# Moving the layer-norm scales of a selective scan from ScalarE to GpSimd and VectorE, with a shifted plan of slots

### What does this kernel compute?

```python
def _layernorm(x, axis=-1, eps=1e-05):
    m = jnp.mean(x, axis=axis, keepdims=True)
    v = jnp.var(x, axis=axis, keepdims=True)
    return (x - m) / jnp.sqrt(v + eps)

# D = 1024 channels, N = 16 states, K = 4 taps, R = 32, L = 256 steps, per batch of 8
proj = hidden_states @ in_proj_w
x, z = jnp.split(proj, 2, axis=-1)                 # each (L, 1024)
...
xc = jax.nn.silu(conv(x, conv_w) + conv_b)         # causal, 4 taps
ssm_p = jnp.einsum('bdl,ed->ble', xc, x_proj_w)    # 32 + 16 + 16 rows
dt_r, Bm, Cm = (rmsnorm(part) for part in ...)
dt = jax.nn.softplus(dt_proj(dt_r) + dt_bias)
def step(h, inp):
    x_t, dt_t, B_t, C_t = inp
    dA = jnp.exp(dt_t[..., None] * A)
    dBx = dt_t[..., None] * B_t[:, None, :] * x_t[..., None]
    h = dA * h + dBx
    y = jnp.einsum('bdn,bn->bd', h, C_t)
    return (h, y)
...
y = (ys + D_param * xc) * jax.nn.silu(z)
return jnp.einsum('bdl,hd->blh', y, out_proj_w)
x = x + _layernorm(_L1_attn_ref(_layernorm(x, axis=-1), ...), axis=-1)
```

### What was edited?

1/sqrt(variance + epsilon) is a power on GpSimd in place of Ln and Exp on ScalarE. VectorE adds epsilon ahead of it and forms the shift (minus mean times scale) behind it; ScalarE only applies scale and shift. So each of the three norms of a batch (one of the input, for two tiles of tokens, two of the output) goes from VectorE to GpSimd, back to VectorE and then to ScalarE. In the plan of slots the square of the B/C/dt rows and their mean, the apply and the first z projection come one slot earlier (on ScalarE the square is now one slot behind and not two), the end of the second output projection one slot later, and in slot 21 `dt` comes behind the ssm products on TensorE. The sort that put `dt` last on ScalarE is gone, so that the softplus of a slot runs ahead of the copy of x or z.

```diff
--- before.py
+++ after.py
@@ -809,9 +809,9 @@
         13: [("dt", 5), ("x", 2), ("y", 2)], 14: [("conv_first", 2)], 15: [("conv", 2)],
         16: [("x_first", 3)], 17: [("dt", 6), ("x", 3), ("y", 3)], 18: [("conv_first", 3)],
         19: [("conv", 3)], 20: [("out_part", 4)],
-        21: [("dt", 7), ("ssm_first", 0), ("ssm", 0), ("y", 4)], 22: [("out_part", 5)],
-        23: [("ssm_mean", 0), ("out_part", 6)], 24: [("out", 1)],
-        25: [("ssm_apply", 0), ("z_first", 0), ("z", 0), ("y", 5)], 26: [("dt", 8), ("z_first", 1)], 27: [("z", 1)],
+        21: [("ssm_first", 0), ("ssm", 0), ("dt", 7), ("y", 4)], 22: [("ssm_mean", 0), ("out_part", 5)],
+        23: [("out_part", 6)], 24: [("ssm_apply", 0), ("z_first", 0)],
+        25: [("z", 0), ("out", 1), ("y", 5)], 26: [("dt", 8), ("z_first", 1)], 27: [("z", 1)],
         28: [("z_first", 2)], 29: [("dt", 9), ("z", 2), ("y", 6), ("out_scale", 1)],
         30: [("z_first", 3), ("z", 3), ("out_apply", 1)], 31: [("out_store", 0)],
     }
@@ -819,18 +819,14 @@
 
 
     AHEAD = {"pool": 3, "act": 2, "dve": 0, "pe": 0, "sp": 0}
-    BEHIND = {"act": {"turn": 1, "x": 1, "z": 1, "conv": 1, "ssm": 2, "ssm_mean": 1, "dt": 1},
-              "dve": {"out": 2}, "pool": {"dt": 1}, "pe": {}, "sp": {}}
+    BEHIND = {"act": {"turn": 1, "x": 1, "z": 1, "conv": 1, "ssm": 1, "ssm_mean": 1, "dt": 1},
+              "dve": {"out": 2}, "pool": {"out": 3, "dt": 1}, "pe": {}, "sp": {}}
     assert DC == 8 and TC == 2 and N % G == 0
     TASKS = {engine: [[] for _ in range(SLOTS)] for engine in AHEAD}
     for engine, behind in BEHIND.items():
         for slot, planned in PLAN.items():
             for name, n in planned:
                 TASKS[engine][slot + behind.get(name, 0)].append((name, n))
-
-
-    for tasks in TASKS["act"]:
-        tasks.sort(key=lambda task: task[0] == "dt")
 
     front = [task for slot in range(SLOTS) for task in PLAN.get(slot, [])
              if task[0] in ("turn", "x", "conv", "z", "ssm", "ssm_mean")]
@@ -869,7 +865,7 @@
     D_skip = sb("D_skip", [P, DC])
     rows_w = sb("norm_w", [RBC, 2])
     ident = sb("ident", [P, P])
-    ln_eps = sb("ln_eps", [P, 2])
+    minus_half = sb("minus_half", [P, TC])
     group_mean = sb("group_mean", [RBC, RBC])
     x_in = sb("x_in", [P, TC, H])
     xnT = sb("xnT", [P, HC, L])
@@ -877,11 +873,12 @@
     rms = sb("rms", [RBC, L])
     stat6 = sb("stat6", [P, 6])
     mean_var = sb("mean_var", [P, TC, 2])
+    var_eps = sb("var_eps", [P, TC])
     rstd = sb("rstd", [P, TC])
     shift = sb("shift", [P, TC])
     out_stats = sb("out_stats", [P, 8])
     norm_w, rms_eps = rows_w[:, 0:1], rows_w[:, 1:2]
-    out_mean_var = out_stats[:, 0:2]
+    out_mean_var, out_var_eps = out_stats[:, 0:2], out_stats[:, 2:3]
     out_rstd, out_shift = out_stats[:, 3:4], out_stats[:, 4:5]
     front_bank = ctx.enter_context(nc.psum_tensor("c_front", [P, 512], F32))
     back_bank = ctx.enter_context(nc.psum_tensor("c_back", [P, 512], F32))
@@ -894,7 +891,7 @@
     rows_stored = sem("rows_stored")
     B_loaded, C_loaded = ([sem(f"{name}_loaded{g}") for g in range(G)] for name in "BC")
     A_ready = sem("A_ready")
-    stats_x, scales_x, xn_ready = sem("stats_x"), sem("scales_x"), sem("xn_ready")
+    var_x, rstd_x, xn_ready = sem("var_x"), sem("rstd_x"), sem("xn_ready")
     front_done, front_read = sem("front_done"), sem("front_read")
     diag_ready = sem("diag_ready")
     z_ready = sem("z_ready")
@@ -905,7 +902,8 @@
     scanned, weighed, summed = sem("scanned"), sem("weighed"), sem("summed")
     y_skip, y_ready = sem("y_skip"), sem("y_ready")
     out_done, out_read, y_used = sem("out_done"), sem("out_read"), sem("y_used")
-    stats_out, scales_out, out_normed = sem("stats_out"), sem("scales_out"), sem("out_normed")
+    var_out, rstd_out = sem("var_out"), sem("rstd_out")
+    shift_x, shift_out, out_normed = sem("shift_x"), sem("shift_out"), sem("out_normed")
     x_ready = sem("x_ready")
     dve_order = sem("dve_order")
     pace = sem("pace")
@@ -1074,7 +1072,7 @@
     def gpsimd(pool):
         X = nc.gpsimd
         X.memset(ident[:], 0.0).then_inc(consts_ready, 1)
-        X.memset(ln_eps[:], LN_EPS).then_inc(consts_ready, 1)
+        X.memset(minus_half[:], -0.5).then_inc(consts_ready, 1)
         X.memset(padded[:, :, :, 0:K - 1], 0.0).then_inc(consts_ready, 1)
         X.memset(rms_eps[:], RMS_EPS).then_inc(consts_ready, 1)
         X.memset(group_mean[:], 0.0).then_inc(consts_ready, 1)
@@ -1106,6 +1104,11 @@
             X.tensor_tensor(state[:, g, :].rearrange("p (n l) -> p n l", n=GN), a,
                             B_all[:, parity, g * GN:(g + 1) * GN, :], ALU.mult).then_inc(input_ready, 1)
 
+        def norm(t, n):
+            b, _ = t
+            pool.wait_ge(var_x, b + 1)
+            X.tensor_tensor(rstd[:], var_eps[:], minus_half[:, 0:TC], ALU.pow).then_inc(rstd_x, 1)
+
         def spread_taps(t, n):
 
             b, _ = t
@@ -1141,8 +1144,13 @@
             X.tensor_tensor(z[:, parity, j, :], xc[:, parity, j, :], z[:, parity, j, :], ALU.mult)\
                 .then_inc(y_ready, 1)
 
+        def out(t, n):
+            b, _ = t
+            pool.wait_ge(var_out, b * TC + n + 1)
+            X.tensor_tensor(out_rstd[:], out_var_eps[:], minus_half[:, 0:1], ALU.pow).then_inc(rstd_out, 1)
+
         return Batches("pool", pool, main, {
-            "norm_apply": spread_taps, "dt": make_dt, "y": gate_y})
+            "norm": norm, "norm_apply": spread_taps, "dt": make_dt, "y": gate_y, "out": out})
 
     def scalar(act):
         A = nc.scalar
@@ -1170,25 +1178,10 @@
                                     scale=A_neg[:, j, g * GN + n:g * GN + n + 1])
             last.then_inc(decay_ready, 1)
 
-        def scales(scales_ready, done, scale, bias, mean_var):
-
-            A.activation(scale, mean_var[:, :, 1], ACT.Ln, bias=ln_eps[:, 0:1])
-            A.activation(bias, mean_var[:, :, 0], ACT.Copy, scale=-1.0).then_inc(scales_ready, 1)
-            act.wait_ge(scales_ready, done + 1)
-            A.activation(scale, scale, ACT.Exp, scale=-0.5).then_inc(scales_ready, 1)
-            act.wait_ge(scales_ready, done + 2)
-            for k in range(scale.shape[1]):
-                last = A.activation(bias[:, k:k + 1], bias[:, k:k + 1], ACT.Copy, scale=scale[:, k:k + 1])
-            last.then_inc(scales_ready, 1)
-            act.wait_ge(scales_ready, done + 3)
-
         def norm_apply(t, n):
 
             b, _ = t
-            if isinstance(b, int) and b == 0:
-                act.wait_ge(consts_ready, 10)
-            act.wait_ge(stats_x, b + 1)
-            scales(scales_x, b * 3, rstd[:], shift[:], mean_var)
+            act.wait_ge(shift_x, b + 1)
             for k in range(TC):
                 last = A.activation(x_in[:, k, :], x_in[:, k, :], ACT.Identity,
                                     bias=shift[:, k:k + 1], scale=rstd[:, k:k + 1])
@@ -1197,8 +1190,7 @@
         def out_scale(t, k):
             b, _ = t
             normed = out_bank(b, k)[:, 0:H]
-            act.wait_ge(stats_out, b * TC + k + 1)
-            scales(scales_out, (b * TC + k) * 3, out_rstd, out_shift, out_mean_var.rearrange("p (o s) -> p o s", o=1))
+            act.wait_ge(shift_out, b * TC + k + 1)
             A.activation(normed, normed, ACT.Identity, bias=out_shift[:], scale=out_rstd[:])\
                 .then_inc(out_normed, 1)
 
@@ -1311,7 +1303,15 @@
             for k in range(TC):
                 after(V.bn_stats(stat6[:], x_in[:, k, :]))
                 after(V.bn_aggr(mean_var[:, k, :], stat6[:]))
-            dve.sem_inc(stats_x, 1)
+            after(V.tensor_scalar(var_eps[:], mean_var[:, :, 1], LN_EPS, None, ALU.add))
+            dve.sem_inc(var_x, 1)
+
+        def norm_apply(t, n):
+            b, _ = t
+            dve.wait_ge(rstd_x, b + 1)
+            dve.sem_inc(pace, 1)
+            after(V.scalar_tensor_tensor(shift[:], mean_var[:, :, 0], -1.0, rstd[:], ALU.mult, ALU.mult))
+            dve.sem_inc(shift_x, 1)
 
         def ssm_apply(t, n):
             b, parity = t
@@ -1338,7 +1338,16 @@
             dve.sem_inc(pace, 1)
             after(V.bn_stats(stat6[:], out_bank(b, k)[:, 0:H]))
             after(V.bn_aggr(out_mean_var[:], stat6[:]))
-            dve.sem_inc(stats_out, 1)
+            after(V.tensor_scalar(out_var_eps[:], out_mean_var[:, 1:2], LN_EPS, None, ALU.add))
+            dve.sem_inc(var_out, 1)
+
+        def out_scale(t, k):
+            b, _ = t
+            dve.wait_ge(rstd_out, b * TC + k + 1)
+            dve.sem_inc(pace, 1)
+            after(V.scalar_tensor_tensor(out_shift[:], out_mean_var[:, 0:1], -1.0, out_rstd[:],
+                                         ALU.mult, ALU.mult))
+            dve.sem_inc(shift_out, 1)
 
         def out_apply(t, k):
             b, _ = t
@@ -1352,8 +1361,9 @@
             dve.sem_inc(x_ready, 1)
 
         return Batches("dve", dve, main, {
-            "norm": norm, "ssm_apply": ssm_apply,
```

(4 more changed lines are left out.)

### What does the profiler show before the change?

One profiled execution on the slowest core, in us unless ns is written; L12 is line 12 of the kernel. 1 busy time (PEld: TensorE's weight loads), 2 busy tenths in 40 slices (PEclk: granted clock), 3 DMA queues, 4 the chain that ended last, 5 costly groups with the idle time before them and its releaser, 6 DMA issues. The chain is left out here.

```text
span 1797.9 us, 21465 instructions
## 1 busy us (share of the span) xinstructions
PE 1648.6 (92%) x6226; PEld 1099.8 (61%) x6226; DVE 1477.6 (82%) x2181; ACT 987.2 (55%) x2090; POOL 875.0 (49%) x668
## 2 busy tenths in 40 slices
PE   7999999999998879999999999999999999675886
PEld 3445444444546468777777777777687777442742
DVE  4778888778874389999999899999899998994545
ACT  3234334333434288787776786886786886551300
POOL 1111211121130187877677777777776777771111
PEclk9999999999999899999999999999999999998898
DMA  8001000000010310300301102103003003002201
GB/s 318 24 13 35 19 19 22 31 18 18 24 35 6 107 65 1 118 1 2 129 1 69 63 1 95 36 1 126 6 1 130 1 1 118 1 1 91 76 30 65
DMA packets 40005, 85.96 MB, mean 48 GB/s; under 512 B 8336, under 2 KB 9616, under 8 KB 39888
## 3 DMA queue, kind: packets, MB, share of 16 engines
q1 hardware_dynamic: 39888, 84.60, 13.5%
HBM read 71.75 MB, written 12.85 MB: 47 GB/s over the span
## 5 line engine op out<-in xcount | busy, mean ns | idle before, releaser
L1106 POOL TENSOR_TENSOR c_state<-c_dtx,c_B_all 128x1024 f32<-128x1024 f32 x256 | 599.4, 2358 | 91.5 <-PE c_y L1371 90.3
L1302 DVE TENSOR_TENSOR_SCAN c_decay<-c_decay,c_state 128x1024 f32<-128x1024 f32 x256 | 586.3, 2290 | 25.7 <-ACT c_decay L1169 11.2
L1371 PE MATMUL c_y<-c_state,c_ident 128*128 128x256 f32 x2048 | 491.4, 384 | 43.0 <-DVE c_state L1304 42.7
L1169 ACT ACTIVATE c_decay<-c_dt,c_A_neg 128x256 f32<-128x256 f32 x1024 | 426.3, 463 | 163.9 <-DVE c_state L1304 147.8
L1371 PEld LDWEIGHTS c_y<-c_state,c_ident 128*128 128x128 f32 x2048 | 386.9, 191 | 129.7 <-DVE c_state L1304 48.7
L1304 DVE TENSOR_TENSOR c_state<-c_decay,c_C_all 128x1024 f32<-128x1024 f32 x256 | 313.4, 1224 | 8.8
L1403 PE MATMUL c_front<-c_xnT,c_in_proj 128*128 128x256 f32 x992 | 239.0, 387 | 17.1 <-ACT c_xc L1232 15.9
L1403 PEld LDWEIGHTS c_front<-c_xnT,c_in_proj 128*128 128x128 f32 x992 | 184.3, 191 | 61.9 <-ACT c_xc L1232 21.1
L690 PE MATMUL a_down_bank<-a_w_down,a_actT 128*128 128x512 f32 x352 | 161.4, 608 | 4.5 <-ACT a_actT L601 4.5
L648 PE MATMUL a_mm<-a_w_gate,a_xnT 128*128 128x512 f32 (+1 forms) x384 | 153.3, 556 | 2.7 <-ACT a_xnT L548 1.4
L648 PE MATMUL a_mm<-a_w_up,a_xnT 128*128 128x512 f32 (+1 forms) x384 | 155.1, 554 | 0.0
(11 more groups left out here) (252 smaller groups left out, 1830.0 us busy)
## 6 DMA issues: line engine op xcount, KB each, us to landing
c_B_all<-bc_rows SPq DMA_DIRECT2D x32, 512.0 KB, 8.1
c_C_all<-bc_rows SPq DMA_DIRECT2D x32, 512.0 KB, 9.0
a_x_in<-x SPq DMA_DIRECT2D x16, 256.0 KB, 2.7
c_in_proj<-in_proj SPq DMA_DIRECT2D x2, 2048.0 KB, 15.5
a_x_res<-x SPq DMA_DIRECT2D x16, 256.0 KB, 2.7
x_after_router<-a_x_out SPq DMA_DIRECT2D x16, 256.0 KB, 2.1
c_x_in<-x_after_router SPq DMA_DIRECT2D x8, 512.0 KB, 4.1
c_x_res<-x_after_router SPq DMA_DIRECT2D x8, 512.0 KB, 3.8
```

The lines of the kernel that those rows point to most:

```text
L1106: X.tensor_tensor(state[:, g, :].rearrange("p (n l) -> p n l", n=GN), a, B_all[:, parity, g * GN:(g + 1) * GN, :], ALU.mult).then_inc(inpu ...
L1169: last = A.activation(decay[g % 2][:, n, :], dt[:, j % 2, :], ACT.Exp, scale=A_neg[:, j, g * GN + n:g * GN + n + 1])
L1302: V.tensor_tensor_scan(hidden, hidden, state[:, g, :], 0.0, ALU.mult, ALU.add).then_inc(scanned, 1)
L1371: last = T_.matmul(y_bank[j % 2][:, 0:L], ident[:], state[:, g, n * L:(n + 1) * L], start=(g == 0 and n == 0), stop=(g == G - 1 and n == G ...
```

### How fast was the old version?

| | |
|---|---|
| median of 3 runs | 1800.94 us (1799.67 to 1803.69) |
| profiled execution | 1799.67 us, span 1797.9 us |
| mean granted TensorE clock | 0.978 |
| TensorE busy | 1648.6 us (92%) |
| VectorE busy | 1477.6 us (82%) |
| ScalarE busy | 987.2 us (55%) |
| GpSimd busy | 875.0 us (49%) |

### What did the forecast say?

The prediction took TensorE to bound most batches. VectorE's terms, -18 + 10 + 10 + 4, gave +6 us, of which about a third, +2 us, should reach the end: 1803 us, range 1792 to 1814.

### Faster or slower?

Slower: a run takes 1.2% more time than it did.

| | before | after |
|---|---|---|
| median | 1800.7 us | 1820.7 us (1820.63 to 1824.67) |
| ratio | | 1.0118, 95% interval 1.0101 to 1.0136 |
| span of the profiled execution | 1797.9 us | 1821.8 us |

A forecast was written before the change was run, and what follows sets the result against it.

The forecast's parts named there:

- Removing ScalarE's small operations and filling its idle time saves VectorE 18 us of waits.: In the scan, most of 12.9 us of waits for the scaled bank and some of 11.2 for decay go: -18 us.
- Softplus ahead of the copy fills 1.41 us of idle time.: On ScalarE in the scan, softplus fits into the 1.41 us idled before a copy; counted within the -18 us.
- The new VectorE operations cost 10 us.: Six small layer-norm operations per batch, about 0.2 us each with settling, over 8 batches: +10 us on VectorE.
- Waiting 1.5 us for the power behind GpSimd's queue, 10 us.: At the second output norm, VectorE waits 1.5 us, 7 times, for the power behind GpSimd's earlier work: +10 us.
- The root of the B, C and dt rows, which VectorE needs from ScalarE, comes half a microsecond later, 4 us.: Moving the B/C mean one slot earlier lengthens VectorE's 1.4 us wait for the root by perhaps 0.5 us: +4 us.
- TensorE bounds most batches, so a third reaches the end.: In the scan, about a third of VectorE's +6 us, +2 us, reaches the end; the last batch takes its share whole.

### Why was the prediction wrong?

The prediction was +2 us, by a sum of +6 us on VectorE of which a third would reach the end; measured were +20 us, outside its range of 1792 to 1814 us. Two steps failed: the cost of the new VectorE operations, put too low by 16 us, and the discount to a third.

**The main cause.** VectorE and its waits for ScalarE pace the scan, and the move of the scales put more onto VectorE than it took away. With the new plan and softplus order alone the kernel took +3.5 us; adding the scales brought it to +20.0 us, so in the whole change the move carries 16.5 us. By itself, with the plan and the order as before, it cost 13.1 us. In the traces the step from plan and softplus order to the whole change puts 19.5 us of busy time on VectorE, 5.1 us of settling (waits for its own results) and 4.3 us of waits for the power on GpSimd. It takes away 8.4 us of waits for the bank that ScalarE scales and for the decays.

The largest part is holding, 11.7 us of the busy time. A small VectorE operation that reads two tensors from SBUF, or adds on two columns, and begins within a GpSimd product stands until that product ends, up to 2.35 us for two numbers per partition. Written with one tensor, one column and a per-partition scalar, with the scales alone moved the same arithmetic cost nothing (ratio 1.0001, 0.9992 to 1.0010, against 1.0075 in the held form). In the whole change it took 6.3 us off (1820.7 to 1814.5 us), net of about 4 us that the new form costs by itself.

**What it said step by step.**

- *Removing ScalarE's small operations and filling its idle time saves VectorE 18 us of waits.* Right in size: the wait for the scaled bank (the output projection that ScalarE scales and shifts) fell from 14.9 to 2.0 us and that for decay from 11.2 to 4.7, together 19.4 us. But the plan of slots, which I had not credited, together with the softplus order takes half of the same waits by itself (scaled bank 7.7 us, decay 7.4). Two parts that remove one wait save it once; each keeps its own costs. That reading would explain why the form that is not held was free on the plan before and still cost 9.7 us on top of the new plan and softplus order (13.2 less 3.5); no run isolated it.
- *Softplus ahead of the copy fills 1.41 us of idle time.* ScalarE's idle time ahead of these copies did shrink, from 19.6 to 5.2 us in all, and nothing was gained: alone it made the kernel 3.3 us slower. The wait for decay stayed (11.2 to 10.9 us), and the root came later (11.0 to 15.0 us).
- *The new VectorE operations cost 10 us.* This is the term that was mis-sized. I priced them by an add of one column, 0.154 us, at 0.2 us each. Busy time grew by 19.3 us, 11.7 of it the holding of 16 two-column operations, and settling added 6.4 us (11.5 to 17.9): 25.7 us in place of 10. The price held for the one-column operations of the output norm (0.154 us each); that a form can be held was left out of it.
- *Waiting 1.5 us for the power behind GpSimd's queue, 10 us.* Too much: the waits for the power of the output norm are at most 0.8 us, 3.3 us in all, and one of 1.0 us at the input norm makes 4.3. The mechanism is there, half as large.
- *The root of the B, C and dt rows, which VectorE needs from ScalarE, comes half a microsecond later, 4 us.* Three times too small: the wait went from 1.4 to 3.3 us a batch, 11.0 to 23.5 us in all. ScalarE shows why. In the kernel before the root waits for TensorE and goes straight on; in the changed one ScalarE first stands 3.34 us for the products ahead of the square, then does softplus and a decay before it comes to the root (timelines of ScalarE, first before, 1100 to 1106 us, then changed, 1103 to 1114.5 us):

```profile
1103.79 0.47 ACT L1262 ACTIVATE c_rms<-c_front,c_norm_w 64x256 f32<-64x256 f32 x1 [2.09 <-PE c_front L1441]
```

```profile
1108.07 0.38 ACT L1248 ACTIVATE c_rms<-c_front 64x256 f32<-64x256 f32 x1 [3.34 <-PE c_front L1442]
1108.85 0.47 ACT L1267 ACTIVATE c_dt<-c_y,c_dt_bias 128x256 f32<-128x256 f32 x1 [0.40 <-PE c_y L1461]
...
1110.77 1.67 ACT L1177 ACTIVATE c_decay<-c_dt,c_A_neg 128x256 f32<-128x256 f32 x4 [0.19 <-ACT c_soft L1272]
1112.38 0.45 ACT L1254 ACTIVATE c_rms<-c_front,c_norm_w 64x256 f32<-64x256 f32 x1
```

- *TensorE bounds most batches, so a third reaches the end.* This step failed as well. TensorE's 97 to 99 busy us in 100 stood beside 95 of VectorE, and I took VectorE's 5 for slack. They were its waits for ScalarE, in its own chain from slot to slot, and not spare time. What came off VectorE by the rewritten operations alone came off the time nearly whole: 15.0 us of busy time and 12.5 us of time with the scales alone (1504.5 to 1489.5; +13.1 to +0.6), 6.3 and 6.3 us in the whole change. The other engines wait for VectorE, and longer after the change: TensorE fell from 99.1 to 97.8 and from 97.4 to 95.1 us busy in the two stretches of 100 us from 1300 to 1500 us, and ScalarE's waits until VectorE is done with a slot grew by 57 us, in part because ScalarE had less to do itself (650 to 1660 us before, 650 to 1690 after):

```profile
ACT c_decay L1169 <- DVE c_state L1304: 145.7, 94, 3.3
...
ACT c_decay L1177 <- DVE c_state L1296: 202.3, 147, 3.5
```

With the measured sizes the same terms come to -19.4 + 25.7 + 4.3 + 12.5 = +23.1 us on VectorE, in a profiled execution that was 23.9 us longer. To mend one of the two steps alone would have given +6 us (no discount) or about +8 (a third of 23); it takes both.

**What holds the small operations.** In the traces the two-tensor shift ended with GpSimd's product (held to 1.07, 1.57 and 2.0 us), and an add of two columns that started 0.04 us ahead of the product took 0.17 us. The Trainium skill, "SBUF — State Buffer", section "SBUF: two separate sides", says that VectorE and GpSimd share a pair of ports as an exclusive lock that lasts the whole instruction: VectorE wants it with two SBUF inputs (against a GpSimd instruction that reads SBUF) or in a two-port mode, and who starts first has it. By that rule, the traces agree, and VectorE's large products too: they read one tensor from PSUM and one from SBUF and took 1.22 or 1.23 us each, 194 of 256 begun within a GpSimd product. The Trainium skill, "VectorE: DVE Perf Modes", section "Mode 2×_2P — use both read ports for one tensor", gives the two-port mode to one-source operations with source and destination in SBUF whose outermost dimension over one is even, or odd and the same in both. The add of two columns, which has such a dimension, was held 2.34 us; the add of one column, which has none, took 0.153 us in all 16 cases of the changed kernel rewritten one column at a time.

### What carries over to other kernels?

When two engines are both over 90% busy, ask what the second waits for before its idle time is called slack. Here VectorE's was waiting for ScalarE, a third engine in its own loop, and what was added to VectorE reached the end nearly whole. Price a small VectorE operation beside long GpSimd work by the form it has, two tensors of SBUF or two columns against one tensor and one column, and not by its size; changing the form took the kernel with the scales alone moved from a ratio of 1.0075 to 1.0001 without moving any work. Parts of a change that remove the same wait are not to be added up.

### What did the runs show of the hardware?

- A per-partition scalar read from SBUF did not bring on the holding: 0.203 to 0.215 us in 16 of 16, of which 14 began within a running GpSimd product.
- The power on GpSimd took 0.55 us on one column and 0.71 on two in the scan, against 0.855 on three columns in another stage.
- The batches of the loop alternate: 125.9 and 128.3 us from root to root in the kernel before, 128.6 to 129.0 and 129.8 to 130.3 in the changed one. In the timeline of the changed kernel, from 889 us on, the two-column add took 2.35 us in every other batch and the shift 1.07 us in the rest.
